# Sort pass of a graph network: the row of bin numbers in f32 in PSUM in place of f16 in SBUF

**Profile.** The page is one execution under the profiler, slowest core; times in us unless marked ns, Lnnn a source line. Parts: engine busy times, 40 slices in busy tenths (PEclk is TensorE's granted clock), DMA queues, the critical chain, the costliest instruction groups (busy, mean ns, idle before and its releaser), DMA issues. The chain is left out here.

```text
span 14797.6 us, 267108 instructions
## 1 busy us (share of the span) xinstructions
PE 11077.6 (75%) x65028; PEld 7015.1 (47%) x65029; DVE 8641.8 (58%) x29459; ACT 4739.8 (32%) x15106; POOL 8485.9 (57%) x13382
## 2 busy tenths in 40 slices
PE   4444434488886999999666766565888988988888
PEld 1000000266663444444344444322777777777776
DVE  6444444488863232222222222496999999999997
ACT  0000000155541111111111111000666666666665
POOL 3666666465653444444155555452777777777775
PEclk9999999999985666665555555586999999999998
DMA  3000000122222222222122222462000000000000
GB/s 141 22 22 23 22 25 17 28 62 61 61 50 48 50 51 51 50 51 46 32 60 62 63 62 62 84 121 39 21 21 21 21 21 21 21 21 21 21 21 21
DMA packets 964483, 635.56 MB, mean 43 GB/s; under 512 B 702110, under 2 KB 886388, under 8 KB 960730
## 3 DMA queue, kind: packets, MB, share of 16 engines
q0 software_dynamic: 257120, 382.51, 10.2%
q1 hardware_dynamic: 691098, 204.26, 7.5%
q10 hardware_dynamic: 15776, 43.25, 0.7%
HBM read 543.05 MB, written 86.47 MB: 43 GB/s over the span
## 5 line engine op out<-in xcount | busy, mean ns | idle before, releaser
L1124 POOL DMA_INDIRECT l1s_node_rows<-node_table,l1s_edge_rows x1216 | 1198.0, 985 | 1431.4 <-DMA l1s_edge_rows<-rows_by_src 706.6
L1209 PE MATMUL l1s_p_outer<-l1s_edge_by_node,l1s_node_rows 128*32 128x64 f32 (+2 forms) x14592 | 1682.2, 336 | 178.5 <-DMA l1s_node_rows<-node_table,l1s_edge_rows 92.8
L1124 POOL DMA_INDIRECT l2s_node_rows<-node_table,l2s_edge_rows x1216 | 1153.2, 948 | 1145.4 <-DMA l2s_edge_rows<-rows_by_src 430.2
L1209 PE MATMUL l2s_p_outer<-l2s_edge_by_node,l2s_node_rows 128*64 128x40 f32 (+1 forms) x4864 | 1046.3, 344 | 669.7 <-ACT l2s_outer L1233 365.4
L461 PE MATMUL rank<-onehot,lower_h 128*128 128x418 f16 x812 | 429.7, 529 | 1462.9 <-remote 1172.4
L1209 PEld LDWEIGHTS l1s_p_outer<-l1s_edge_by_node,l1s_node_rows 128*32 128x32 f32 (+2 forms) x14592 | 993.6, 164 | 993.5 <-issue 818.1
L1209 PEld LDWEIGHTS l2s_p_outer<-l2s_edge_by_node,l2s_node_rows 128*64 128x64 f32 (+1 forms) x4864 | 848.2, 233 | 1045.7 <-ACT l2s_outer L1233 465.7
L744 POOL DMA_INDIRECT l_source_rows<-node_table,l_edge_rows x928 | 919.2, 991 | 624.9 <-issue 366.0
L474 POOL DMA_INDIRECT rows_by_src<-row_s,pos_i x812 | 818.6, 1008 | 791.4 <-issue 410.7
L1233 ACT COPY l1s_outer<-l1s_p_outer 128x264 f32<-128x264 f32 x1216 | 449.9, 380 | 2197.7 <-PE l1s_p_outer L1209 1723.7
L1991 POOL DMA_INDIRECT l_source_rows<-node_table,l_edge_rows x914 | 896.3, 981 | 317.0 <-issue 239.1
(11 more groups left out here) (510 smaller groups left out, 29318.6 us busy)
## 6 DMA issues: line engine op xcount, KB each, us to landing
l_xv_by<-h_turned_l SPq DMA_DIRECT2D x120, 320.0 KB
l_source_rows<-node_table,l_edge_rows POOLq DMA_INDIRECT x1842
l_xs_by<-h_turned_l SPq DMA_DIRECT2D x40, 640.0 KB
rows_by_src<-pad_rows_s ACTq DMA_DIRECT2D x23, 1026.0 KB
l1s_edge_rows<-rows_by_src SPq DMA_DIRECT2D x304, 76.0 KB
l2s_edge_rows<-rows_by_src SPq DMA_DIRECT2D x304, 76.0 KB
l1s_node_rows<-node_table,l1s_edge_rows POOLq DMA_INDIRECT x1216
l2s_node_rows<-node_table,l2s_edge_rows POOLq DMA_INDIRECT x1216
```

Of the source, the lines that this page charges most:

```text
L1124: pool.indirect_dma_start(xg[q][:, s, :], None, table, bass.IndirectOffsetOnAxis(ap=pay[q][:, s, S_DST:S_DST + 1].bitcast(U32), axis=0)).t ...
L1209: ins = nc.tensor.matmul(p_o[rows, j % RING, col:col + n], xg[q][:, s, lhs], rhs(eh[q % RING][:, s, :, :]), start=True, stop=True, skip_gr ...
```

**Starting point.**

- median of three runs: 14,840.51 us
- profiled execution, and its span: 14,799.53 us, 14,797.6 us
- second pass of the sort: first and last compare start: 144.3 us, 2643.6 us
- first and last scatter start: 184.4 us, 2719.4 us
- busy from 400 to 2400 us: VectorE, TensorE, GpSimd: 882.73 us, 825.82 us, 1287.53 us
- from one `before` addition to the next, GpSimd at rest (1580.15, 1581.54 us): 1.39 us
- granted TensorE clock in the second pass: 1.00

**Computes.**

```python
edge_index = jnp.stack([src, dst])
h = jnp.maximum(_layernorm(x, axis=-1), 0.0)
x = x + _L0_gnn_ref(h, node_vec1, src, dst, edge_attr_4, edge_attr_12, ...)
...
    agg = jax.ops.segment_sum(messages, row, num_segments=N_NODES)
...
x = x + _L3_gnn_ref(h, edge_attr_16, edge_attr_4, ...)
```

**Patch.** A PSUM bank `bin_ids` is taken for the length of the second pass. VectorE copies the first 392 bin numbers (f32) into it once, and both compares of each tile read the numbers from there. The one-hots that they write stay f16 in SBUF, and everything else is as it was.

```diff
+            bin_ids, ids_copied = ctx2.enter_context(nc.psum_tensor("bin_ids", [P, 512], F32)), sem2("ids_copied")
...
                     dve.sem_inc(placed, 4)
+                    nc.vector.tensor_copy(bin_ids[:, 0:ALL_S], K["iota_f"][:, 0:ALL_S]).then_inc(ids_copied, 1)
+                    dve.wait_ge(ids_copied, 1)
...
-                                nc.vector.tensor_scalar(onehot[:, b, RS], K["iota_h"][:, 0:ALL_S], key_s[:, bass.ds(tile, 1)], None, ALU.is_equal)
-                                nc.vector.tensor_scalar(onehot[:, b, RD], K["iota_h"][:, 0:ALL_D], key_d[:, bass.ds(tile, 1)], None, ALU.is_equal).then_inc(hot, 1)
+                                nc.vector.tensor_scalar(onehot[:, b, RS], bin_ids[:, 0:ALL_S], key_s[:, bass.ds(tile, 1)], None, ALU.is_equal)
+                                nc.vector.tensor_scalar(onehot[:, b, RD], bin_ids[:, 0:ALL_D], key_d[:, bass.ds(tile, 1)], None, ALU.is_equal).then_inc(hot, 1)
```

**Predicted.** GpSimd's scatters and VectorE's one-hots were taken to alternate as the second pass's bound, scatters alone afterwards. Up to 455 us saved, less 35 for the first chunk and slips: 14,840 - 420 = 14,420 us, between 14,360 and 14,520.

**Outcome.** Change in run time: +2.8%.

The changed kernel takes 15,234.12 us (median of ten runs, 15,185.54 to 15,331.62), the kernel before 14,833.72 us (ten runs, 14,755.61 to 14,879.25). The ratio is 1.028, 95% interval 1.0253 to 1.0307.

The account below looks back on a forecast made before the run.

Parts of the forecast that it names:

- Which engine bounds the pass: Sort's second pass: GpSimd's scatters and VectorE's one-hots alternate as the bound; GpSimd loses 380.6 us in 15 waits for positions.
- Its floor of 2,079 us: Second pass: without waits for positions after the first chunk, 1,624 scatters x 1.28 us bound it, where 2,534 us passed.
- That a compare which reads f32 from PSUM is not held: Second pass: scatters hold back the f16 SBUF compare, not one reading f32 from PSUM; up to 455 us less.
- the hold: Second pass: during scatters the addition to `before` stands 7.62 us after its one-hot's apparent end; 1162.4 us idle.
- Up to 0.2 us more a tile: VectorE's tile in the second pass: dearer compare takes it from 1.39 to about 1.6 us, 45 us a chunk.
- The way named for the other side: Second pass: hold belongs to output or addition, starving stays, 56 us more, 14,895 us; slower by over 0.2%: chance 0.07.

**Why the prediction was wrong.**

**The main cause.** The change lengthens a tile of VectorE from 1.38 to 1.69 us, because the wide compare takes 621 ns in place of 365, and takes away none of the time in which scatters hold VectorE back (its waits on the compare are 1,348.1 us after 1,162.4). GpSimd therefore waits longer for the positions of a chunk, 837.8 us in 28 waits where it was 380.6 us in 15, and the pass ends 401 us later, against the 400 us between the medians. Two parts make it up. Each wait is longer, 29.9 us after 25.4 (837.8 / 28 and 380.6 / 15), which over 28 waits is 127 us; in the trace the one-hots of 11 to 14 tiles fall into each wait of the changed kernel, 12.4 on average, and 0.31 us on each is an estimate of 3.8 of these 4.5 us. And 13 more chunks have a wait, as those that ran in step are lost: 13 x 25.4 = 330 us, less the 66 us by which scatters out of step are quicker. A first scatter 10 us later is the rest.

Other lengthenings of the tile cost time in the same order, each beside the kernel before on a second chip: 0.11 us a tile (f32 read from SBUF) cost 139 us, 0.23 us (the f16 compare made twice) 236 us, 0.71 us (the addition rebuilt as two operations out of PSUM) 545 us. On a third chip, where the kernel before was hardly ever in step (26 waits of 23.4 us, 15,171 us), the change cost 250 us or 1.63%, 237 us of it in the pass: there the 28 waits were 30.9 us each.

**Which engine bounds the pass: right.** The prediction had GpSimd's scatters and VectorE's one-hots alternate as the bound, with GpSimd losing its wait for positions. The 457 us that this wait grew by bear it out. Its floor of 2,079 us, all 1,624 scatters back to back, was reached by no run: of the two kernels in which GpSimd no longer waits for positions, both with scatters further apart, the faster took 2,398 us from first to last scatter.

**That a compare which reads f32 from PSUM is not held: this step failed.** After the change the addition still stood 8.14 us behind the compare, and VectorE's waits there grew from 1,162.4 to 1,348.1 us. By the Trainium skill, page "SBUF — State Buffer", section "Who interferes with whom", a VectorE instruction with at most one input in SBUF and outside the modes that use two ports does not contend with GpSimd. By that rule the changed compare would have run free, and in its own duration it did: 611 to 626 ns in all 812 tiles, where the compare out of SBUF had taken up to 556 ns beside scatters and 316 to 321 away from them. The trace disagrees that such a contention is the hold, for the completion came 8 us late all the same. With the addition rebuilt to read one tile from SBUF as well, 1,247.3 us of waits remained. What decides is how GpSimd issues: with scatters 1.91 us apart no such wait was left. With five semaphore increments ahead of each scatter, which put about 3 us in place of 1.27 between every tenth scatter or so and the next, 160.2 us were left of 1,404.4 on the same chip, and that kernel, with the dear compare in it, ran in 14,836 us beside 15,421 without the increments.

**Up to 0.2 us more a tile: mis-sized.** The wide compare went from 365 to 621 ns, and the free tile grew by 0.31 us where up to 0.2 had been added. The estimate took the reduction out of PSUM (559 ns) as an upper bound, which it was not. Reading f32 from SBUF the same compare took 440 ns (420 with no scatter within 3 us), so the bank and not the type alone makes it dear. The Trainium skill, "VectorE: DVE Perf Modes", section "Mode 2×_2P — use both read ports for one tensor", has one tensor streamed through two SBUF ports at once, and PSUM with one; these two times agree with it.

**The way named for the other side: right in direction, far too small.** It had the hold remain and 20 tiles in 14 pairs of chunks cost 0.2 us more, 56 us. It put the hold on the output or the addition. The addition is excluded: moved behind the two picks, it still started in the same instant as TensorE's matmul, 8.07 us after the compare that both wait for. The output was not varied. It also counted one wait in two chunks after the change, and so missed that the chunks without a wait were those in which a tile of 1.38 us and a scatter of 1.27 us had drawn each other to 1.45 us. In each of the six traces with a tile of 1.49 us or more and scatters as before, all 28 chunks have their wait.

**Was it the bank?** Only by the longer compare. Nothing collided there: the compare out of PSUM took 611 to 626 ns in every tile, and TensorE's three matmuls of a tile took 529, 555 and 524 ns both before and after. The narrow compare alone from PSUM gave a ratio of 1.0023 (0.9995 to 1.0051), while making the f16 compare twice, with no PSUM in it, gave 1.0152 (1.013 to 1.0175) and 28 waits of 866.9 us in all.

**Left open.** What holds the completion is not shown: that it is GpSimd's backlog of scatter work is inferred from the pauses, and the queue or port in question was not seen. Why a tile of 1.38 us fell into step in nearly every second chunk on one chip and in hardly any on the third is open too; on the second chip the kernel before was timed (15,180 us) but not traced. Later stages, whose code is the same, differ between chips as well: after the last scatter's start the kernel before took 12,079 us on the first chip (14,797.6 - 2,718.2) and 12,305 us on the third (15,216.4 - 2,911.7).

**What to carry to other kernels.**

When an engine stands idle behind an instruction that has apparently ended, find out first on what the length of the idle time depends (the other engine's pace, the operands, the order) before an operand is moved to cure it. Ask of a cure what it costs if the wait stays: here 0.31 us in each tile that is made while the other engine waits, and the step itself. An instruction that is no longer lengthened by the other engine can still be late in telling that it is done. And look for stretches in which the same code runs without the wait, since they tell what the cure must bring about: here the scatters at 1.45 us.

**What the runs showed of the hardware that was not expected.**

- Beside back-to-back indirect scatters of GpSimd, 1.27 us apart, the completion of VectorE's compare reaches VectorE itself and TensorE late, by up to 8.9 us in the changed kernel and 9.9 us in the one before. The delay builds up: in one chunk of the changed kernel the first wait, 1.71 us, comes after some ten scatters, and 3.98, 6.03, 6.05 and 8.14 us follow, the last after nearly thirty. It outlives the scatters: the last held addition of that chunk starts at 1497.0 us, 7.3 us after the last scatter's end. With gaps of about 3 us between scatters after every ten or so, the longest wait was 4.1 us.
- The two effects are separate: the f16 compare out of SBUF takes 316 to 321 ns away from scatters and up to 556 ns beside them, the one out of PSUM 611 to 626 ns in both places, and both are held.
- In held stretches tiles came most often 9.8 us apart in the changed kernel, and 11.2 us apart in both kernels with one more VectorE instruction a tile, a compare of 336 ns in one and an addition of 234 ns in the other. In the changed kernel 204 of the 217 intervals above 5 us lie within 0.06 us of a multiple of 0.70 us.
- Five semaphore increments ahead of every scatter did not space the scatters evenly; they gathered into idle times of about 2 us after every ten scatters or so.
